# Cross-attention and low-rank expert layer on eight cores: the low halves of the probabilities come last in each value product, behind a wait of their own

**Trace summary.** How to read it: one execution, slowest core, us unless ns; L and a number is a source line. 1 busy time by engine, 2 the same in 40 slices (tenths; PEclk the granted TensorE clock), 3 DMA queues, 4 the chain that set the end, 5 groups by cost and what they waited for, 6 DMA issues and landing times.

```text
span 625.3 us, 7929 instructions; the slowest of 8 cores (620.5 to 625.3 us)
## 1 busy us (share of the span) xinstructions
PE 602.4 (96%) x2888; PEld 435.6 (70%) x2888; DVE 421.8 (67%) x542; ACT 361.3 (58%) x485; POOL 241.3 (39%) x211
## 2 busy tenths in 40 slices
PE   4999999999999999999999999999999999999997
PEld 4887886787775556556888887787775566565775
DVE  2768946455576779887455656645665779887765
ACT  2458657345326767778356557544425767777543
POOL 0354736211205755555353436302204664647000
PEclk8899999999999999999999999999999999999989
DMA  6947745654421013243335644645420004243542
GB/s 192 297 150 262 237 154 168 198 165 160 147 67 34 1 35 135 71 132 113 123 102 169 201 135 138 203 144 188 139 97 0 1 2 136 87 136 114 186 148 88
DMA packets 22935, 82.18 MB, mean 131 GB/s; under 512 B 2544, under 2 KB 2800, under 8 KB 22896
## 3 DMA queue, kind: packets, MB, share of 16 engines
q1 hardware_dynamic: 20880, 76.03, 37.7%
q10 hardware_dynamic: 2016, 5.64, 2.5%
HBM read 79.04 MB, written 2.62 MB: 131 GB/s over the span
## 4 chain that ended last, share of the span: by engine, by line
PE 79%; DVE 6%; POOL 5%; ACT 5%; issue 3%; DMA 2%; SPq 0%; ACTq 0%; DVEq 0%
PE ps_s L513 10%; PE ps_s L515 10%; PE ps_s L514 10%; PE ps_pv L513 4%; PE ps_pv L514 4%; PE ps_pv L515 4%; PE ps_c L558 3%; PE ps_wo L513 3%; PE ps_wo L514 3%; PE ps_wo L515 3%; PE ps_s L713 3%; PE ps_s L707 3%; PE ps_s L709 3%; PE ps_s L708 3%; PE ps_c L513 2%
## 5 line engine op out<-in xcount | busy, mean ns | idle before, releaser
L495 POOL TENSOR_TENSOR p_lo<-e,p_hi 128x512 fp32r<-128x512 f32 x96 | 125.5, 1310 | 141.6 <-ACT p_hi L808 141.6
L513 PE MATMUL ps_s<-w_hi,kv_hi 128*128 128x512 f32 x320 | 132.9, 415 | 7.5 <-DVE w_lo L386 7.2
L515 PE MATMUL ps_s<-w_hi,kv_lo 128*128 128x512 f32 x320 | 126.0, 394 | 0.0
L514 PE MATMUL ps_s<-w_lo,kv_hi 128*128 128x512 f32 x320 | 125.8, 393 | 0.0
L386 DVE TENSOR_TENSOR s_lo<-stage,s_hi 128x1024 fp32r<-128x1024 f32 x68 | 92.4, 1377 | 42.8 <-ACT s_hi L381 40.6
L381 ACT ACTIVATE s_hi<-stage 128x1024 fp32r<-128x1024 f32 x68 | 70.5, 1055 | 46.1 <-PE ps_pv L515 19.9
L801 ACT ACTIVATE e<-ps_s,exp_scale 128x512 f32<-128x512 f32 x96 | 65.8, 685 | 46.6 <-PE ps_s L713 46.2
L386 DVE TENSOR_TENSOR kv_lo<-stage,kv_hi 128x1024 fp32r<-128x1024 f32 x56 | 70.3, 1255 | 16.9 <-ACT kv_hi L381 16.1
L513 PEld LDWEIGHTS ps_s<-w_hi,kv_hi 128*128 128x128 f32 x320 | 61.1, 191 | 20.8 <-DVE w_lo L386 9.1
L479 POOL TENSOR_TENSOR n<-kn,n 128x512 f16<-128x512 f32 x32 | 43.7, 1370 | 71.9 <-ACT n L867 71.9
L998 DVE TENSOR_REDUCE mx<-ps_c 128x1 f32<-128x512 f32 x96 | 63.9, 681 | 10.2 <-PE ps_c L558 10.1
(11 more groups left out here) (185 smaller groups left out, 1083.9 us busy)
## 6 DMA issues: line engine op xcount, KB each, us to landing
stage<-in_w_stream SPq DMA_DIRECT2D x76, 512.0 KB, 3.7
stage<-in_ctx_t SPq DMA_DIRECT2D x32, 512.0 KB, 4.2
stage<-in_w_kv SPq DMA_DIRECT2D x20, 512.0 KB, 4.3
stage<-x_s SPq DMA_DIRECT2D x17, 512.0 KB, 4.3
xr<-in_x ACTq DMA_DIRECT2D x4, 512.0 KB, 11.6
x_s<-xt ACTq DMA_DIRECT2D x4, 512.0 KB, 3.8
xo<-in_x ACTq DMA_DIRECT2D x1, 512.0 KB, 3.4
out<-y ACTq DMA_DIRECT2D x2, 256.0 KB, 2.1
```

The costliest lines, as they stand in the source:

```text
L495: nc.gpsimd.tensor_tensor(p_lo[:, i % 3, :], e32[:, i % E_SLOTS, :], p_hi[:, i % 3, :].bitcast(F32), ALU.subtract).then_inc(s_plo, 1)
L513: nc.tensor.matmul(o, w[0], x[0], start=first, stop=False)
L514: nc.tensor.matmul(o, w[0], x[1], start=False, stop=False)
L515: return nc.tensor.matmul(o, w[1], x[0], start=False, stop=last)
```

**Old kernel.**

| | before |
|---|---|
| measured time, median of 3 runs | 626.64 us (625.91 to 643.96) |
| profiled execution: its own time, span of its slowest core | 627.14 us, 625.3 us |
| TensorE products, weight loads: busy | 602.4 us (96%), 435.6 us (70%) |
| VectorE, ScalarE, GpSimd busy | 421.8 us (67%), 361.3 us (58%), 241.3 us (39%) |
| `p_lo`, GpSimd subtraction of 128x512, 96 of them | 125.5 us, 1310 ns each |

**Task.**

```python
x = x + xattn(layernorm(x), ctx)      # then x = x + ffn(layernorm(x))

def xattn(latents, context):
    kv = concat([context, latents], axis=1)                 # 1536 keys
    q, k, v = latents @ Wq, kv @ Wk, kv @ Wv                # heads of 128
    q, k = rms_norm(q, q_norm_w), rms_norm(k, k_norm_w)
    probs = softmax(q @ k.T / sqrt(128))                    # float32
    return (probs @ v) @ Wo

def ffn(x):                                                 # 64 experts of rank 16, top 16
    gates = softmax(top_k(x @ Wr.T, 16))
    return 2 * einsum('nkr,kdr->nd', (x @ A) * gates, B)
```

**Change tried.** The trio of a value product was issued by the helper `three`, behind one wait for the low halves: v_hi by p_hi, v_hi by p_lo, v_lo by p_hi. It is now issued as v_hi by p_hi and v_lo by p_hi, behind a wait for the high halves, and then v_hi by p_lo, behind the wait for the low halves. The third still signals `s_pv`. Nothing else differs.

```diff
@@ value_product(i), TensorE @@
-                    pe.wait_ge(s_plo, i + 1)
                     cols = slice(g % HPC * DH, (g % HPC + 1) * DH)
-                    three(ps_pv[:, 0, :], (v_hi[:, t, cols], v_lo[:, t, cols]),
-                          (p_hi[:, i % 3, :], p_lo[:, i % 3, :]), t == 0, t == KT - 1).then_inc(s_pv, 1)
+                    pe.wait_ge(s_phi, i + 1)
+                    nc.tensor.matmul(ps_pv[:, 0, :], v_hi[:, t, cols], p_hi[:, i % 3, :], start=t == 0, stop=False)
+                    nc.tensor.matmul(ps_pv[:, 0, :], v_lo[:, t, cols], p_hi[:, i % 3, :], start=False, stop=False)
+                    pe.wait_ge(s_plo, i + 1)
+                    nc.tensor.matmul(ps_pv[:, 0, :], v_hi[:, t, cols], p_lo[:, i % 3, :], start=False,
+                                     stop=t == KT - 1).then_inc(s_pv, 1)
```

More of the change, by code:

```diff
@@ L570, in value_product @@
                             pe.wait_ge(s_kn, query_norm(half, GRP - 2) + 1)
+                    cols = slice(g % HPC * DH, (g % HPC + 1) * DH)
+                    pe.wait_ge(s_phi, i + 1)
+                    nc.tensor.matmul(ps_pv[:, 0, :], v_hi[:, t, cols], p_hi[:, i % 3, :], start=t == 0, stop=False)
+                    nc.tensor.matmul(ps_pv[:, 0, :], v_lo[:, t, cols], p_hi[:, i % 3, :], start=False, stop=False)
                     pe.wait_ge(s_plo, i + 1)
-                    cols = slice(g % HPC * DH, (g % HPC + 1) * DH)
-                    three(ps_pv[:, 0, :], (v_hi[:, t, cols], v_lo[:, t, cols]),
-                          (p_hi[:, i % 3, :], p_lo[:, i % 3, :]), t == 0, t == KT - 1).then_inc(s_pv, 1)
+                    nc.tensor.matmul(ps_pv[:, 0, :], v_hi[:, t, cols], p_lo[:, i % 3, :], start=False,
+                                     stop=t == KT - 1).then_inc(s_pv, 1)
                 def denominator(g):
```

**Estimate beforehand.** The prediction took TensorE to bound the two attention stages. From 626.6 us it took off 1.6 us of waiting for GpSimd's low halves, counting nothing for the extra wait, giving 625.0 us, range 623.0 to 627.6.

**After the run.** Run time stayed within half a per cent, down by 0.28%.

The change makes the kernel faster by 0.28%: the ratio of the time after to the time before is 0.9972, with a 95% interval of 0.996 to 0.9984. On 626.6 us that is 1.75 us, to about 624.9 us. (The plain median of the 20 runs after, 642.07 us, is no measure of the change, since in 12 of them some cores had a lower granted clock, about 0.95 and once 0.81, while the other 8 lie at 623.65 to 625.71 us and 12 of the 20 before the change, free of this, at 625.15 to 627.65 us.)

The account below looks back on a forecast made before the run.

Parts of the forecast that it names:

- TensorE sets the pace: In the two attention stages TensorE was taken as the limit: busy all 20.00 us of 20 us, VectorE only 16.62.
- most of what is removed stays removed: TensorE is busy on both sides of the removed waits, so most of 1.9 to 2.8 us should stay gained.
- The wait, not the order, brings the gain: Value trios: the gain was to come from moving the low-halves wait, 1.9 us at 6 places; no product is removed.
- The two products in front cover the waits: In value trios the low-halves wait comes 0.46 us later, covering the longest recorded wait of 0.4 us.
- The extra wait in the trio costs nothing: Before each trio's third product: the pitch stays 0.23 us, a weight load taking 0.19 us, so nothing was counted.
- The outcome feared: Wait inside the trio exposes the third product's weight load, 96 times 0.19 us, about 643 us; slower by over 2%: 0.03.
- The sum: Whole kernel: 626.6 us less 1.6, of 1.9 to 2.8 with a little given back at VectorE waits, gives 625.0 us.

**Why the prediction was right, and where its sum was off.**

The main cause: TensorE, which has work throughout the attention stages, no longer stands still for GpSimd's low halves of the probabilities. The time fell by 1.75 us (ratio 0.9972, 0.996 to 0.9984), and the stretch from the first score product to the last value product by 1.6 us (388.66 to 387.08 us), while its recorded wait for the low halves went from 1.9 us at 6 places to 0.3 us at one.

- **TensorE sets the pace: right. So most of what is removed stays removed: about half did.** In 20 us of the attention stage it was busy for 20.00 us before and after, and through most of the first two groups of each half its lead over the old schedule stayed the same within 0.03 us for eleven steps in a row. But of about 3.0 us that it won at single places 1.6 us were left at the end (last point).
- **The wait, not the order, brings the gain: right.** With the new order but one wait for the low halves in front, the kernel measured 1.0002 times the time before (0.9988 to 1.0015), and the wait of 1.9 us was there as before.
- **The two products in front cover the waits: right, except at the end of the last stage.** The prediction took 0.46 us of cover to be enough for the longest recorded wait of 0.4 us. With one product in front the stretch became 1.0 us shorter, with two 1.6 us. With the low halves left out and no wait for them at 93 of the 96 tiles it was also 1.6 us shorter. At the last tile but one the third product still waited 0.3 us, and its weight load 0.7 us.
- **The extra wait in the trio costs nothing: right.** In 92 of the 96 trios the product behind it starts 0.23 to 0.24 us after the one ahead, as before; the other four lie at the end of the last stage, where the low halves were late. The outcome feared, 96 weight loads laid bare and some 643 us, did not come.
- **The sum, "1.6 (of 1.9 to 2.8, with a little given back at later waits on VectorE)": right in its result, mis-sized in both of its terms.** What the change removed was about 3.0 us. By the starts of the score products, from one to the next, TensorE won 0.47, 0.24, 0.25 and 0.33 us at the first value products of the four groups of the first half, about as much in the second, and 0.4 us near the end. The recorded waits hid this: at the first value product of the second group TensorE is shown idle for 0.01 us only, since the product ahead is shown longer than it holds the engine back, and the weight load's wait is put down to ScalarE's copy of `ps_pv`. Weight loads that waited for that copy went from 3.7 us at 6 places to 1.1 us at 2. What was given back was also more than a little, about 1.4 us. With TensorE ahead of its old schedule, VectorE came to the softmax sums of one group per half 0.13 us after GpSimd had begun a subtraction, where it had come 0.11 us ahead of one before. Its product `rdiag` took 1.70 us instead of 0.69, and TensorE waited 0.5 us for it, a wait that did not exist before. With GpSimd made to wait for `rdiag` there, the stretch was 2.3 us shorter than before instead of 1.6 us. A new wait for a row maximum of VectorE took another 0.24 us per half, and some 0.2 us lie in smaller pieces whose cause stays open. That the two errors cancelled, and the time came out within 0.2 us of the predicted 625.0 us, was luck.

**What to carry to other kernels.**

Put the products whose operands are ready ahead of those that wait for the slowest helper engine, each with its own wait: on TensorE, which runs in order, a wait that is already met was free in the middle of a trio; one product ahead of it won 1.0 us, two won 1.6 us. Bound the gain by the waits that end there, looking at when each thing waited for really ended, since the profile may name the wrong one of two, and at the distance of the starts, since overlapping records hide idle time. Then check what the earlier schedule runs into on the other engines: a shift of a quarter of a microsecond decided which of two engines went first, and cost 0.8 us.

**What the runs showed of the hardware.**

A subtraction on GpSimd and a two-input product on VectorE, all inputs in SBUF, hardly ran side by side; whichever began first ran at its own pace and the other took longer. With VectorE first by 0.11 us, `rdiag` took 0.69 us and the subtraction 1.72 us (1.27 us elsewhere). With GpSimd first by 0.13 us, the subtraction ended on its 1.28 us and `rdiag` took 1.70 us, ending 0.55 us after the subtraction (247.53 and 246.98). In either order the two together took 1.83 us, where their lengths alone add up to 1.96 us. In the changed kernel `rdiag` is made eight times; in the six of them that began while a subtraction ran, it ended 0.55 us after that subtraction. With an explicit order between the two they took 0.69 and 1.27 us.

The Trainium skill, on the page "SBUF — State Buffer", section "Who interferes with whom", says that a VectorE instruction with two SBUF inputs contends with a GpSimd instruction that reads SBUF, and that the order of issue decides which of them is blocked. This trace agrees: 0.69 and 1.72 us in one order, 1.70 and 1.28 us in the other.

While TensorE issued without a break, a product with float16 operands, 128x512, is shown as 0.38 us long, but the next one started 0.21 to 0.22 us later. So a pause of TensorE can be 0.2 us longer than the idle time in the records: at the first value product of the second group it lost 0.24 us, and the records show 0.01 us idle.
